# Causal attention in half-block units: maxima, split, exponentials and values per four heads, and row maxima written by a ScalarE copy

**Trace summary.** How to read it: one execution, slowest core, us unless ns; L and a number is a source line. 1 busy time by engine, 2 the same in 40 slices (tenths; PEclk the granted TensorE clock), 3 DMA queues, 4 the chain that set the end, 5 groups by cost and what they waited for, 6 DMA issues and landing times.

```text
span 228.3 us, 4771 instructions; the slowest of 8 cores (219.3 to 228.3 us)
## 1 busy us (share of the span) xinstructions
PE 180.3 (79%) x1361; PEld 95.6 (42%) x1376; DVE 150.8 (66%) x277; ACT 114.8 (50%) x228; POOL 80.8 (35%) x106
## 2 busy tenths in 40 slices
PE   7955989696989897979755979979688889778651
PEld 2311434233333234557433646654454455536311
DVE  2379898599999945474762847772878972344535
ACT  2367987977678114641022626565462437645310
POOL 0565698758999861200131113030110101100000
PEclk9998899979999999975575879999999999999855
DMA  4340000000000000065581000000000001000000
GB/s 109 115 175 0 3 0 4 0 0 0 0 3 0 0 3 0 24 138 121 128 117 30 4 3 3 4 0 4 1 3 1 3 1 26 4 1 3 11 6 6
DMA packets 6703, 6.03 MB, mean 26 GB/s; under 512 B 1080, under 2 KB 5976, under 8 KB 6680
## 3 DMA queue, kind: packets, MB, share of 16 engines
q1 hardware_dynamic: 6176, 5.16, 9.7%
q10 hardware_dynamic: 504, 0.57, 0.9%
HBM read 4.64 MB, written 1.05 MB: 25 GB/s over the span
## 4 chain that ended last, share of the span: by engine, by line
PE 34%; DVE 25%; issue 18%; ACT 9%; DMA 7%; SPq 2%; DVEq 1%; ACTq 1%; POOL 1%; another core or an unknown queue 0%; POOLq 0%
DVE part_max L924 5%; DVE state L830 5%; PE ps L1319 5%; PE ps L1300 4%; PE ps L1279 4%; DMA state<-max_t 4%; DVE ps L815 3%; PE ps L1091 2%; ACT decay L605 2%; DMA qk_dram<-bc_rest 2%; ACT c_sb L617 2%; PE ps L1095 2%; DMA k_stack<-qk_dram 2%; DVE state L1058 2%; PE ps L1376 1%
## 5 line engine op out<-in xcount | busy, mean ns | idle before, releaser
L924 DVE TENSOR_REDUCE part_max<-ps 128x4 f32<-128x512 f32 x72 | 46.6, 684 | 20.2 <-PE ps L1283 12.2
L676 ACT ACTIVATE state<-ps 128x512 f32<-128x512 f32 x72 | 38.6, 598 | 24.2 <-PE ps L1300 22.8
L484 POOL TENSOR_TENSOR read<-state,c_sb 128x512 f32<-128x512 f32 x28 | 35.6, 1284 | 10.1 <-DVE state L830 8.9
L1157 PE MATMUL ps<-read,early 128*128 128x512 f32 x64 | 33.7, 611 | 1.0 <-POOL read L484 0.4
L1279 PE MATMUL ps<-k_stack,state 128*128 128x512 bf16 (+3 forms) x92 | 28.7, 364 | 3.9 <-DMA k_stack<-qk_dram 1.9
L537 POOL TENSOR_SCALAR_AFFINE_SELECT state<-state 128x1024 f32<-128x1024 f32 x8 | 8.7, 1093 | 58.2 <-ACT state L676 58.2
L1300 PE MATMUL ps<-state,k_stack 128*128 128x128 bf16 x288 | 23.8, 227 | 5.3 <-DMA state<-max_t 4.1
L1300 PEld LDWEIGHTS ps<-state,k_stack 128*128 128x128 bf16 x288 | 19.3, 102 | 12.1 <-issue 9.8
L1319 PE MATMUL ps<-state,v_aug 128*32 128x128 f32 x576 | 23.0, 285 | 1.6 <-ACT state L676 0.7
L1139 PE MATMUL ps<-bc_parts,pick 128*128 128x512 bf16 x29 | 11.5, 396 | 9.6 <-DVE state L830 7.3
L1319 PEld LDWEIGHTS ps<-state,v_aug 128*32 128x32 f32 x576 | 14.3, 112 | 8.4 <-issue 7.0
(11 more groups left out here) (216 smaller groups left out, 274.1 us busy)
## 6 DMA issues: line engine op xcount, KB each, us to landing
late<-late_in SPq DMA_DIRECT2D x1, 937.0 KB, 5.8
state<-qk_dram SPq DMA_DIRECT2D x6, 96.0 KB
state<-qk_dram SPq DMA_DIRECT2D x3, 192.0 KB
xs<-xs_in ACTq DMA_DIRECT2D x2, 256.0 KB, 4.6
k_stack<-qk_dram SPq DMA_DIRECT2D x6, 64.0 KB
early<-early_in SPq DMA_DIRECT2D x1, 336.0 KB, 6.1
x_halves<-x_halves_in SPq DMA_DIRECT2D x1, 256.0 KB, 6.0
qk_dram<-parts_home SPq DMA_DIRECT2D x4, 64.0 KB, 1.5
```

Source lines behind the costliest of these rows:

```text
L484: pool.tensor_tensor(read[:, k % READS, :], state[:, k, :], c_sb[:, k % COPIES, :], ALU.mult)\
L676: act.activation(probs[:, e % PROBS, quad * QUAD:(quad + 1) * QUAD, :].rearrange("p h q -> p (h q)"), ps[:, x % 3, :], ACT.Exp, scale=SCAL ...
L924: dve.tensor_reduce(part_max[:, first[0], first[1]:first[1] + 4], ps[:, 3 + n % 3, :].rearrange("p (b k) -> p b k", b=4), AX.X, ALU.max)\
L1157: last = pe.matmul(ps[:, h, :], ident, read[:, k % READS, :], start=False, stop=(n == NS - 1))
```

**Timings so far.**

- median of 3 runs: 229.89 us (229.75 to 235.78)
- profiled execution, its own time: 230.16 us
- its span, slowest core (all: 219.3 to 228.3): 228.3 us
- PE busy: 180.3 us (79%)
- DVE busy: 150.8 us (66%)
- ACT busy: 114.8 us (50%)
- POOL busy: 80.8 us (35%)

**Computes.**

```python
x = _L0_conv_ref(x, ...)                      # Mamba: scan over 1024 tokens, group norm, SiLU, + x
t = _to_tokens(x)                             # [8, 1024, 64]
t = t + _L1_attn_ref(_ln_t(t), w_attn, w_proj)
t = t + _L1_ffn_ref(_ln_t(t), router_w, router_b, expert_w, expert_b)

# _L1_attn_ref
att = jnp.einsum('bqhd,bkhd->bhqk', q, k) * scale
att = jnp.where(causal[None, None, :, :], att, -jnp.inf)
att = jax.nn.softmax(att, axis=-1)            # exp(att - row maximum) / sum
out = jnp.einsum('bhqk,bkhd->bqhd', att, v).reshape(Bt, Tt, Ct)
return out @ w_proj
```

**Patch.** The unit of all attention work becomes (block, quad), a quad being four heads. A slot holds one maxima unit and one exponential unit of one quad; all lags and task steps are restated in the shorter slots. Block i now has i+1 maxima units for each quad, then a final reduction, a split, a transposing matmul and a copy for each quad. The probabilities are held in 20 places of one bank each, where there were 10 of two.

The rows of maxima are no longer moved by a DMA. A matmul against the identity writes the 12 rows of the first quad, or all 24 of both, to partitions 96 and up of the bank, and ScalarE copies them to the same partitions of `q_stack`, repeated for four heads. `k_stack` gets rows that are one only for the head that owns the row of maxima; these and the ones of the other rows come from a new input `own_rows_in` by one DMA early in the kernel, and the eight GpSimd memsets of `k_stack` during the scan go.

```diff
-MAX_PER_SLOT = 2
-LAG = 5
-TASK_LAG = 2
+ROW_GROUPS = [(i, quad) for i in ORDER for quad in range(2)]
+MAX_UNITS = [(g, [(h, j) for h in range(QUAD * g[1], QUAD * g[1] + QUAD) for j in range(g[0] + 1)][4 * u:4 * u + 4])
+             for g in ROW_GROUPS for u in range(g[0] + 1)]
+EXP_UNITS = [(i, quad, j) for i, quad in ROW_GROUPS for j in [i] + list(range(i))]
+VALUE_UNITS = [(i, quad, j) for i, quad in ROW_GROUPS for j in list(range(i)) + [i]]
+LAG = 8
+TASK_LAG = 3
...
-CHAIN = (("mix", 0), ("statistics", 1), ("logits", 2), ("gate_exp", 3), ("more", 3), ("rank", 4), ("weigh", 5),
-         ("total", 5), ("kept_t", 5), ("bias", 6), ("finish", 7))
+CHAIN = (("mix", 0), ("statistics", 2), ("logits", 4), ("gate_exp", 6), ("more", 6), ("rank", 8), ("weigh", 10),
+         ("total", 10), ("kept_t", 10), ("bias", 12), ("finish", 14))
...
-STEPS = {'heads': 1, 'attn_t': 1, 'centre': 1, 'variance': 2, 'router': 1, 'project': 1, 'expert': 1}
-HEADS_LAG = 2
+STEPS = {'heads': 2, 'attn_t': 2, 'centre': 2, 'variance': 4, 'router': 2, 'project': 2, 'gates': 2, 'expert': 2,
+         'out': 2}
+HEADS_LAG = 3
...
     for unit in EXP_UNITS:
-        at = max(at + 1, last_max[unit[0]] + LAG)
+        at = max(at + 1, last_max[unit[:2]] + LAG)
         exp_slot[unit] = at
...
     for unit in VALUE_UNITS:
-        at = max(at, exp_slot[unit] + 1)
+        at = max(at, exp_slot[unit] + 2)
...
 # SyncE
+                sp.dma_start(k_stack[KQ:P, :, :].bitcast(F32), own_rows_in).then_inc(own_rows_loaded, 16)
...
-                sp.wait_ge(filled, 3 + H)
                 sp.wait_ge(q_zeroed, 1)
                 fetch_stacks(0)
...
 # GpSimd
-                    if NS + 4 <= k < NS + 4 + H:
-                        fill_stack(k - NS - 4)
...
-                            pool.wait_ge(exped, 2 * e + 2)
-                            pool.affine_select(out=probs[:, e % PROBS], in_=probs[:, e % PROBS],
-                                               pattern=[[0, H], [1, P]], compare_op=ALU.is_ge, fill=0.0, base=0,
+                            pool.wait_ge(exped, e + 1)
+                            pool.affine_select(out=probs[:, e % (2 * PROBS)], in_=probs[:, e % (2 * PROBS)],
+                                               pattern=[[0, QUAD], [1, P]], compare_op=ALU.is_ge, fill=0.0, base=0,
...
 # ScalarE
-                            act.copy(max_t[:, block(arg)], ps[0:3 * H, 7, 0:P // 2].bitcast(BF16))\
+                            act.wait_ge(q_zeroed, 1)
+                            i, quad = arg
+                            rows, heads = slice(MAX_ROWS, MAX_ROWS + 12 * (quad + 1)), slice(QUAD * quad, QUAD * (quad + 1))
+                            act.copy(q_stack[rows, heads, block(i)],
+                                     ps[rows, 7, 0:P].unsqueeze(1).to_broadcast([12 * (quad + 1), QUAD, P]))\
                                .then_inc(misc_emptied, 1)
-                            act.wait_ge(misc_emptied, misc_number(kind, arg) + 1)
-                            act.dma_start(q_stack[KQ:KQ + 3, :, block(arg)], max_t[:, block(arg)])\
-                               .then_inc(max_in[MAXIMA_ORDER.index(arg) % 2], 16)
...
 # TensorE
                     if j == i:
-                        n = MAXIMA_ORDER.index(i)
-                        pe.wait_ge(max_in[n % 2], 16 * (n // 2 + 1))
+                        pe.wait_ge(misc_emptied, misc_number("maxima", (i, quad)) + 1)
...
-                    for quad in range(2):
-                        x = 2 * e + quad
-                        if x >= 3:
-                            pe.wait_ge(exped, x - 2)
-                        for h in range(quad * QUAD, (quad + 1) * QUAD):
-                            last = pe.matmul(ps[:, x % 3, block(h % QUAD)], k_stack[:, h, block(j)],
-                                             q_stack[:, h, block(i)], start=True, stop=True)
-                        last.then_inc(weights_ps, 1)
+                    if e >= 3:
+                        pe.wait_ge(exped, e - 2)
+                    for h in range(quad * QUAD, (quad + 1) * QUAD):
+                        last = pe.matmul(ps[:, e % 3, block(h % QUAD)], k_stack[:, h, block(j)], q_stack[:, h, block(i)],
+                                         start=True, stop=True)
+                    last.then_inc(weights_ps, 1)
...
-                        last = pe.transpose(bank[0:3 * H, 0:P // 2].bitcast(BF16),
-                                            max_parts[:, n % 2, :, :].rearrange("p r h -> p (r h)"), ident_bf[:, :])
+                        last = pe.matmul(bank[MAX_ROWS:MAX_ROWS + rows, 0:P],
+                                         max_parts[:, n // 2 % 2].rearrange("p a r h -> p (a r h)")[:, 0:rows],
+                                         ident_bf[:, :], start=True, stop=True)
...
                     if maxes:
-                        scores_for_maxima(MAX_PER_SLOT * s)
+                        scores_for_maxima(s)
                     for unit in exps:
                         scores(*unit)
-                    for n in range(1, len(maxes)):
-                        scores_for_maxima(MAX_PER_SLOT * s + n)
                     for unit in values:
                         add_values(*unit)
```

More of the change, by code:

```diff
@@ L40 @@
 KQ = 9 * DH
+MAX_ROWS = 96
 SCALE = float(DH) ** -0.5
@@ L77 @@
 ORDER = (0, 1, 2, 3, 4, 5, 6, 7)
[L78 to L81, removed]
-MAX_PER_SLOT = 2
-LAG = 5
-TASK_LAG = 2
+ROW_GROUPS = [(i, quad) for i in ORDER for quad in range(2)]
[3 more added lines that the diff above has]
+VALUE_UNITS = [(i, quad, j) for i, quad in ROW_GROUPS for j in list(range(i)) + [i]]
+FIRST_USE = [min(n for n, (g, _) in enumerate(MAX_UNITS) if g[0] >= first) for first in (0, 2, 4)]
+LAG = 8
+TASK_LAG = 3
 EPILOGUES = ((0, 1, 2, 3), (4, 5))
 BY_TOKENS = (6, 7)
-CHAIN = (("mix", 0), ("statistics", 1), ("logits", 2), ("gate_exp", 3), ("more", 3), ("rank", 4), ("weigh", 5),
-         ("total", 5), ("kept_t", 5), ("bias", 6), ("finish", 7))
+CHAIN = (("mix", 0), ("statistics", 2), ("logits", 4), ("gate_exp", 6), ("more", 6), ("rank", 8), ("weigh", 10),
+         ("total", 10), ("kept_t", 10), ("bias", 12), ("finish", 14))
 GATE_PARTS = 2
-STEPS = {'heads': 1, 'attn_t': 1, 'centre': 1, 'variance': 2, 'router': 1, 'project': 1, 'expert': 1}
-HEADS_LAG = 2
+STEPS = {'heads': 2, 'attn_t': 2, 'centre': 2, 'variance': 4, 'router': 2, 'project': 2, 'gates': 2, 'expert': 2,
+         'out': 2}
+HEADS_LAG = 3
 WARM = (2, 2)
@@ L101, in attention_slots @@
 def attention_slots():
-    last_max = {i: max(n for n, (k, _) in enumerate(MAX_UNITS) if k == i) // MAX_PER_SLOT for i in ORDER}
+    last_max = {g: max(n for n, (k, _) in enumerate(MAX_UNITS) if k == g) for g in ROW_GROUPS}
     exp_slot, at = {}, -1
     for unit in EXP_UNITS:
-        at = max(at + 1, last_max[unit[0]] + LAG)
+        at = max(at + 1, last_max[unit[:2]] + LAG)
         exp_slot[unit] = at
@@ L109, in attention_slots @@
     for unit in VALUE_UNITS:
-        at = max(at, exp_slot[unit] + 1)
+        at = max(at, exp_slot[unit] + 2)
         value_slot[unit] = at
     tasks, done = [], {}
+    for g in ROW_GROUPS:
+        tasks.append((last_max[g] + TASK_LAG, "maxima", g))
     for i in ORDER:
-        tasks.append((last_max[i] + TASK_LAG, "maxima", i))
-        done[i] = max(value_slot[i, j] for j in range(i + 1))
+        done[i] = max(value_slot[i, quad, j] for quad in range(2) for j in range(i + 1))
         tasks.append((done[i] + HEADS_LAG, "heads", i))
@@ L125, in attention_slots @@
             tasks.append((at, "gates", (g, part)))
-            at += 1
+            at += STEPS["gates"]
         for i in blocks:
@@ L129, in attention_slots @@
             at += STEPS["expert"]
-        tasks.append((at + 1, "out", g))
-        end = at + 2
+        tasks.append((at + STEPS["out"], "out", g))
+        end = at + STEPS["out"]
     for i in BY_TOKENS:
@@ L135, in attention_slots @@
     tasks.sort(key=lambda task: task[0])
-    slots = max(task[0] for task in tasks) + 1
-    return [(MAX_UNITS[MAX_PER_SLOT * s:MAX_PER_SLOT * (s + 1)],
+    slots = max(max(task[0] for task in tasks), max(value_slot.values())) + 1
+    return [(MAX_UNITS[s:s + 1],
              [u for u in EXP_UNITS if exp_slot[u] == s],
@@ L156, in build_program @@
     late_in = nc.dram_tensor("late_in", [P, LATE_W], F32, kind="ExternalInput").ap()
+    own_rows_in = nc.dram_tensor("own_rows_in", [P - KQ, H, T // 2], F32, kind="ExternalInput").ap()
     out = nc.dram_tensor("out", [P, BANK], F32, kind="ExternalOutput").ap()
@@ L336, in build_program @@
             sem(n) for n in ("max_ps", "maxed", "max_final", "max_chain", "max_parts_ready"))
-        max_in = [sem(f"max_in_{n}") for n in range(2)]
+        own_rows_loaded = sem("own_rows_loaded")
         weights_ps, exped, diag_masked, values_added, sums_copied = (
@@ L372, in misc_number @@
             return MISC_ORDER.index((kind, arg))
+        LAST_IN_MOE = [max(range(r, len(EXP_UNITS), 2 * PROBS)) for r in (12, 13)]
```

(115 more changed lines are left out.)

24 lines of the change are left out of this document (9 added, 15 removed).

**Effect.** New time over old: 1.0326, so slower.

| | before | changed |
|---|---|---|
| median of 6 runs each, us | 234.25 (229.75 to 235.94) | 237.03 (236.07 to 241.73) |
| ratio to before, 95% interval | | 1.0326 (1.0241 to 1.0412) |
| profiled execution, own time / span, us | 230.16 / 228.3 | 238.01 / 236.3 |
| spans of the 8 cores, us | 219.3 to 228.3 | 230.4 to 236.3 |
| mean span of all cores, us | 224.9 (15 runs) | 232.4 (4 runs) |

The change made the kernel 3.3% slower. The ratio and the last line leave out runs in which one die (cores 0 to 3 or 4 to 7) ran longer at a lower clock, or whose time was over 1.5% above the fastest of the same kernel, which is why the ratio is larger than that of the two medians.

A forecast was written before the change was run, and what follows sets the result against it. TensorE and VectorE together bound the attention while maxima are taken, then TensorE alone. Savings of 4.5 us (head) and 1.5 (tail), less 1.5 for waits, make 4.5: 229.9 becomes about 225.4, predicted 225.3 us, 8 in 10 between 218.5 and 230.5.

The forecast's parts named there:

- the tail: Attention's end, after the last maxima unit: 16 half units of exponentials remain where 22 did; 1.5 us of 3.4 counted saved.
- waits of a few tenths of a us can now come sixteen times: TensorE's waits for splits of the maxima, with eight more reductions, splits, transposes and wider copies: 1.5 us lost.
- The sign: TensorE's wait for a split in the kernel before: 2.0 us, only once, cited in the 1.5 us cost.
- The strongest way to the other side: TensorE waits about 0.7 us for each of sixteen splits while VectorE lags: 236 us; slower by over 2%, chance 0.08.
- Scores and values cost the same, whether all heads come at once or in two halves: TensorE's work in attention hardly changes: scores and values of a block of keys cost 0.55 and 0.57 us either way.
- The head: Attention's start: first scores waited for the 8.36 us DMA of maxima, TensorE idle 4.1 us; a ScalarE copy saves 4.5 us.

**Why the prediction was wrong.**

The kernel became 3.3% slower (ratio 1.0326, interval 1.0241 to 1.0412; 237.03 us), outside the range of 218.5 to 230.5 us, where a gain of 2% had been forecast. **The main cause is the order of GpSimd's work: the change put splits of the maxima behind masks that wait for exponentials, and TensorE, in order too, stood at the transposes.** Moving each mask two slots later in GpSimd's list, and nothing else, took the mean span of the cores from 232.4 to 226.2 us (224.9 before the change) and the ratio to 1.0021 (0.9959 to 1.0082). TensorE's waits for splits fell with it on every core, from 7.1 to 8.6 us in all to 1.6 to 3.0 us.

The 7.5 us of mean span can be split by three runs, each part good to about 1 us: 0.8 us less with the copy alone in the kernel before (224.1 us), 2.1 us more for the halving with masks later (226.2), 6.2 us more for the masks in their old place (232.4). The 2.1 us hold the price of the smaller batches, less what the tail gives; no run parts them.

- **The failed step: "waits of a few tenths of a us can now come sixteen times. I count 1.5 us back".** In place of 1.5 us the masks ahead of the splits cost 6.2 us. TensorE's waits ahead of the transposes, on the core with the least low clock, went from 3.3 to 10.8 us. The prediction looked at how far behind its last maxima unit a split is asked for (3 short slots), and not at what stands ahead of it in GpSimd's own list. The schedule answers that: a quad's mask stands 8 slots after its last maxima unit, and the split of the next quad, of block i, stands i + 4 slots after that same unit. In block 5 the mask is therefore one slot ahead of the split, and the split waits for an exponential issued a slot earlier, for the mask (0.63 us) and then takes its own 1.2 us. The second quad of block 2 has a mask one slot ahead as well. On that core these were the three quads whose splits ended over 4 us after the start of their final maximum; with masks later none took over 2.0.
- **The sign was in a row that the prediction used.** It counted the one wait for a split in the kernel before, 2.0 us, as rare. That wait is the same mechanism: the mask of block 2 ran from 130.42 us, the split of block 3 followed at 131.46, and TensorE stood at the transpose until 132.81. Every one of the eight cores had it, at 2.0 us.
- **The strongest way to the other side** was put at 236 us, near what came, and it named the right wait, TensorE for the splits. But it laid it to VectorE lagging, so the nearness of the number is in part luck. In block 5 of the changed kernel VectorE had finished 3.0 us before the split began (144.2 and 147.2 us on the profiled core). A chance of 0.08 for slower by over 2% was too low for what that row showed.
- **"Scores and values cost the same, whether all heads come at once or in two halves"** was wrong, and the rows that it cited showed whole batches only: eight score matmuls took 0.55 us as one batch and four 0.37 to 0.40, sixteen value matmuls 0.57 and eight 0.36. TensorE's work in the attention rose from 74.7 to 83.0 us, an estimate from the starts of its weight loads. As the main cause it falls, since with the masks later this work stayed (82.6 us) and the loss went. Joining the batches again, with masks and splits both two slots later, brought the work back to 74.1 us and gained no time: the mean span was 229.9 us, against 228.6 us with small batches. In the kernel before, the smaller batches may cost 2.7 us; only one run stands behind that.
- **The head, 4.5 us to be saved by dropping the DMA of the maxima,** was misread and oversized. The DMA of 8.36 us belonged to the second block of queries. The scores of the first block had run at 113.96 us, right behind the transpose of the second, and not first at 122.45:

```profile
113.24 0.28 PE L1334 MATMUL ps<-ident_bf,max_parts 128*24 128x128 bf16 x1
...
113.96 1.06 PE L1300 MATMUL ps<-state,k_stack 128*128 128x128 bf16 x8
...
122.45 1.01 PE L1300 MATMUL ps<-state,k_stack 128*128 128x128 bf16 x8 [4.06 <-DMA state<-max_t]
```

The wait of 4.1 us there was real, but only on this core, the slowest; on the seven others TensorE stood idle for 0.5 to 1.6 us at the same place. With the copy alone in the kernel before, the wait is gone, the mean span was 224.1 us, 0.8 us less, and the ratio 0.9879 (0.9657 to 1.0101). With the whole change the profiled core had its gain for a while and gave it back: the sums of block 3 were copied at 141.7 us against 146.7 before, those of block 4 at 159.9 against 159.8, those of block 5 at 183.1 against 177.9.

- **The tail** did get shorter, from 40.1 to 31.9 us after the start of the last maxima unit on that core. But this unit came at 204.4 us where it had come at 188.2. Work moved forward, none went away, and the 1.5 us counted for it show in no run.
- **The clock** has a smaller share. The changed kernel's profiled core had a granted clock of 0.67 from 150 to 170 us, that is, part of the time at 1.2 GHz and part at 2.4, after TensorE had stood at a transpose:

```profile
140.00:150.00 10.00, 7.89 (x117) 5.19 (x116) 6.69 (x13) 6.26 (x12) 2.65 (x10) 0.99 0.01 2
150.00:160.00 10.00, 10.00 (x71) 3.60 (x71) 2.10 (x4) 4.22 (x9) 0.03 (x1) 0.67 0.01 2
```

After the length of the window come the busy times of PE, PEld, DVE, ACT and POOL, then the clock: TensorE looks full at 10.00 while VectorE has 2.10. Only part of that is the clock, as VectorE has 3.3 to 4.7 us in this window on the other cores, which ran at full clock. Seven of eight cores had a stretch at the lower level between 150 and 180 us, one of eight before. Put at the same mean clock of 0.91, by a line through the spans of all cores against their clocks, the kernels stand at 226.1 us before, 232.3 changed and 226.8 with the masks later. By this estimate the clock explains about 1.3 of the 7.5 us, and part of that may itself follow from the waits.

The Trainium skill ("TensorE: Matmul & The Clock Gate", section "Architectural detail: the array is 16× 32×32, not 1× 128×128") calls GpSimd a strict FIFO on each of its processors: what comes first in its queue is done first. The trace agrees: a split whose input was ready began 3 us later, right behind the mask.

What stays open is why joining the batches paid in neither order of TensorE's list (both maxima units first, or one ahead of the scores and one behind). The waits ahead of scores, of the transposes of the attention's result and of the experts grew by about as much as the work fell. No run shows what bound it there.

**What to carry to other kernels.**

Where an engine takes its list in order, look for each new wait at what stands ahead of the work on the engine that does it, not only at how long the work takes: splits of 1.2 us each cost 6.2 us in sum behind a step that waits for something else. When all lags are restated in shorter slots, write down for each such engine which task comes just ahead of which, before and after. A larger lag is no substitute for that: here, asking for the splits two slots later made the mean span 3.5 us longer, moving both splits and masks two slots later gave 3.8 us back, and moving the masks alone gave 6.2. A task whose result is needed late (here the mask, whose values come last in their block) belongs behind the tasks that others wait for. And before a long wait is counted as a saving, look at the other cores: the 4.1 us of the slowest core were 0.5 to 1.6 us on the others.

**What the runs showed of the hardware.**

Small batches on TensorE had a fixed price in this kernel, where the kind of matmul alternates. From the starts of the weight loads at full clock: values (128 rows, 32 columns, f32) 0.57 us for sixteen, 0.36 for eight, so about 0.15 us of each batch is fixed; scores (128 by 128, bf16) 0.55 us for eight and 0.37 to 0.40 for four, so about 0.2 us. The Trainium skill ("TensorEngine Tiling (Array Packing)", section "Key Properties") says that changing the tiling mode drains TensorE; the numbers here fit that, but no run separates a drain from the waits on semaphores that also stand between two batches.

On GpSimd a mask of 128x512 took 654 ns and one of 128x1024 took 1093, so halves cost 1.2 times the whole. A split of 128x4 took as long as one of 128x8 (186 to 200 ns for each of its four steps), so twice the splits are twice the time.
